# Masked token layer with a streamed weight: finer load groups for x and the mask, and small loads issued later

**Profile.** The page is one execution under the profiler, slowest core; times in us unless marked ns, Lnnn a source line. Parts: engine busy times, 40 slices in busy tenths (PEclk is TensorE's granted clock), DMA queues, the critical chain, the costliest instruction groups (busy, mean ns, idle before and its releaser), DMA issues.

```text
span 222.5 us, 3930 instructions
## 1 busy us (share of the span) xinstructions
PE 183.4 (82%) x1465; PEld 90.2 (41%) x1465; DVE 173.0 (78%) x281; ACT 61.5 (28%) x145; POOL 39.4 (18%) x68
## 2 busy tenths in 40 slices
PE   0168468779899999999899898999997697999970
PEld 0011111122222432344333136326786345999960
DVE  0448779999998999999999948695884774788840
ACT  1000000000001429722110003698421303677740
POOL 7920000000001010000000002010007150466651
PEclk9999995999999999999999999999999589999998
DMA  6899999999999999999999708930001013220000
GB/s 173 315 407 422 421 423 423 415 424 420 420 403 409 411 409 405 401 416 371 418 424 421 290 1 289 430 134 6 0 7 36 12 49 77 68 78 26 15 27 0
DMA packets 13007, 57.29 MB, mean 257 GB/s; under 512 B 2656, under 2 KB 5378, under 8 KB 7740
## 3 DMA queue, kind: packets, MB, share of 16 engines
q1 hardware_dynamic: 10964, 54.85, 62.1%
q0 software_dynamic: 1088, 2.12, 2.8%
q10 hardware_dynamic: 936, 0.08, 0.3%
HBM read 52.47 MB, written 5.02 MB: 258 GB/s over the span
## 4 chain that ended last, share of the span: by engine, by line
PE 34%; DVE 33%; DMA 16%; issue 9%; SPq 3%; POOL 2%; ACT 1%; DVEq 0%; POOLq 0%
DVE ring L704 19%; DMA ring<-in_w_main 14%; PE bank L1301 6%; PE bank L1311 6%; PE bank L1051 5%; PE bank L1102 3%; DVE cum L877 2%; PE bank L1234 2%; PE bank L1212 2%; PE bank L1165 2%; PE bank L1181 2%; PE bank L1148 2%; PE bank L1188 2%; DVE att L914 1%; POOL sorted_rows L518 1%
## 5 line engine op out<-in xcount | busy, mean ns | idle before, releaser
L1051 PE MATMUL bank<-ring,xT 128*64 128x512 f32 (+1 forms) x320 | 82.0, 644 | 25.5 <-DVE ring L704 15.3
L704 DVE TENSOR_TENSOR ring<-ring,maskt 128x2048 f32<-128x2048 f32 (+1 forms) x39 | 85.6, 2228 | 9.9 <-DMA ring<-in_w_main 9.8
L1051 PEld LDWEIGHTS bank<-ring,xT 128*64 128x64 f32 (+1 forms) x320 | 20.8, 143 | 79.0 <-DVE ring L704 37.4
L569 ACT ACTIVATE hraw<-bank 128x512 f32<-128x512 f32 x2 | 1.2, 597 | 83.9 <-DVE stats L708 83.9
L525 POOL DMA_DIRECT2D h_rows<-hraw x4 | 2.4, 608 | 114.6 <-ACT hraw L569 114.6
L535 POOL DMA_INDIRECT out_tower<-kraw,ks x15 | 17.0, 1137 | 19.9 <-DVE kraw L1019 11.4
L667 ACT ACTIVATE cum<-bank,att 128x128 f32<-128x128 f32 x60 | 17.2, 369 | 8.1 <-PE bank L1301 8.0
L1301 PE MATMUL bank<-gl,att 128*128 128x128 f32 x120 | 16.1, 277 | 0.7 <-ACT gl L657 0.6
L1301 PEld LDWEIGHTS bank<-gl,att 128*128 128x128 f32 x120 | 14.6, 192 | 1.3 <-ACT gl L657 1.1
L518 POOL DMA_INDIRECT sorted_rows<-rows,slot_i x8 | 7.8, 971 | 28.4 <-DVE slot_i L790 26.6
L1059 PE MATMUL bank<-restart,ones_bf 128*128 128x512 bf16 x42 | 11.9, 437 | 0.0
(11 more groups left out here) (158 smaller groups left out, 211.4 us busy)
## 6 DMA issues: line engine op xcount, KB each, us to landing
ring<-in_w_main SPq DMA_DIRECT2D x38, 1024.0 KB, 12.5
sorted_rows<-zero_rows SPq DMA_DIRECT2D x4, 726.0 KB, 16.3
ring<-in_w1b SPq DMA_DIRECT2D x1, 2064.0 KB, 8.1
ring<-in_w SPq DMA_DIRECT2D x1, 2048.0 KB, 13.7
maskt<-in_m_main SPq DMA_DIRECT2D x3, 512.0 KB, 13.0
xT<-in_x_t SPq DMA_DIRECT2D x1, 1248.0 KB
ring<-in_w_main SPq DMA_DIRECT2D x2, 512.0 KB
ks<-sorted_rows SPq DMA_DIRECT2D x15, 66.0 KB, 1.8
```

Source lines behind the costliest of these rows:

```text
L704: nc.vector.tensor_tensor(v[:, r:r + step], v[:, r:r + step], m, ALU.mult).then_inc(masked, 1)
L1051: mm = nc.tensor.matmul(sums(half)[s * B:(s + 1) * B, :], xT[0:k, t, :], v[0:k, i, s * NU:(s + 1) * NU, :], start=(t == GT - 1), stop=(t = ...
```

**Starting point.**

- median of 3 runs: 224.26 us (223.83 to 225.04)
- profiled execution, its own time: 224.2 us
- its span in the trace: 222.5 us
- busy: PE / DVE / ACT / POOL: 82% / 78% / 28% / 18% of the span
- DMA read from HBM / written: 52.47 MB / 5.02 MB
- chain that ended last: PE / DVE / DMA / issue: 34% / 33% / 16% / 9%

**Task.**

```python
def tok(x, weight, bias, mask):          # x 64x5000, weight 16x5000x128, mask 5000x128
    W = weight * mask[None, :, :]
    return jnp.einsum('bg,egp->bep', x, W) + bias[None, :, :]

h = tok(x, weight, bias, mask)           # 64 x 16 x 128
h = h + attn(layernorm(h), gamma, w_qkv, b_qkv, w_a, b_a, w_out, b_out)
h = h + ffn(layernorm(h), Ws, bs, W1, b1, W2, b2)    # 8 experts, one for each row
```

**Patch.** x is loaded in three groups instead of one, and the mask in five groups with other borders; they are issued behind chunks 0, 2 and 5 (x) and 0, 1, 3, 6 and 11 (mask). The first chunk now holds tile 0 and the short rest tile, and not tile 38 and the rest tile; the loads of the rest tile have a semaphore of their own. PE waits for each group of x when it needs it. ACT loads its function table first, waits until DVE has masked two chunks, and only then issues its small loads. DVE builds its constants at chunk 5 instead of 3, and what needs the small loads (the bias parts on DVE, a small product on PE) moves from chunks 3 to 11 to chunks 12 to 17.

```diff
-MASK_GROUPS = ((0, 2), (2, 10), (10, 18), (18, 26), (26, 38))
+MASK_GROUPS = ((0, 3), (3, 7), (7, 15), (15, 27), (27, GT))
+MASK_AT = (0, 1, 3, 6, 11)
+X_GROUPS = ((0, 5), (5, 15), (15, GT))
+X_AT = (0, 2, 5)
...
-            ts = (GT - 1, GT) if c == 0 else range(TC * (c - 1), TC * c)
+            ts = (0, GT) if c == 0 else range(TC * c - 1, TC * c + 1)
...
+            def load_x(g):
+                t0, t1 = X_GROUPS[g]
+                sp.dma_start(xT[:, t0:t1, :], x_main[:, t0:t1, :]).then_inc(x_in[g], 16)
+
+            def load_rest():
+                sp.dma_start(chunk_view(0)[0:KREM, 1, :, :], w_rest[0]).then_inc(rest_in, 16)
+                sp.wait_ge(ones_in, 2)
+                sp.dma_start(maskt[0:GREM, GT, :], m_rest).then_inc(rest_in, 16)
+                sp.dma_start(xT[0:GREM, GT, :], x_rest).then_inc(x_in[0], 16)
 
             for n in range(2 * NCH):
                 load_chunk(n)
-                if n < len(MASK_GROUPS):
-                    load_mask(n)
+                if n in MASK_AT:
+                    load_mask(MASK_AT.index(n))
                 if n == 0:
-                    sp.dma_start(xT[0:GREM, GT, :], x_rest).then_inc(x_in, 16)
-                    sp.dma_start(xT[:, 0:GT, :], x_main).then_inc(x_in, 16)
+                    load_rest()
+                if n in X_AT:
+                    load_x(X_AT.index(n))
...
         def _(act):
+            act.preload_act_table_set("natural_log_exp_and_others")
+            act.wait_ge(masked, 2)
             for dst, src in ((gamma_sb[:], gamma), (bq_sb[:], bq), (bk_sb[:], bk), (ba_sb[:], ba), (ws_sb[:], w_s),
                              (bs_bc[:], b_s.broadcast_to([P, NX]))):
                 act.dma_start(dst, src).then_inc(small_in, 16)
...
             for n in range(NCH):
-                if n == 3:
+                if n == 5:
                     constants()
-                if 6 <= n < 10:
-                    bias_parts(n - 6)
-                if n == 11:
+                if n == 12:
+                    bias_constants()
+                if 13 <= n < 17:
+                    bias_parts(n - 13)
+                if n == 17:
...
                 pe.wait_ge(masked, n + 1)
+                if half == 0:
+                    pe.wait_ge(x_in[x_group(c)], 16 * (1 + (x_group(c) == 0)))
...
-            pe.wait_ge(x_in, 32)
             for n in range(NCH):
-                if n == 5:
+                if n == 14:
```

More of the change, by code:

```diff
@@ L216, in build @@
         mask_in = [sem(f"mask_in{i}") for i in range(len(MASK_GROUPS))]
-        x_in = sem("x_in")
+        x_in = [sem(f"x_in{i}") for i in range(len(X_GROUPS))]
+        rest_in = sem("rest_in")
         ones_in = sem("ones_in")
@@ L301, in rows_of, with x_group @@
         def rows_of(c):
-            ts = (GT - 1, GT) if c == 0 else range(TC * (c - 1), TC * c)
+            ts = (0, GT) if c == 0 else range(TC * c - 1, TC * c + 1)
             return [(t, P if t < GT else KREM) for t in ts]
         def slot_in_count(n):
[L308 to L311, removed]
+            return 16 * (n // NSLOT + 1)
         def mask_group(c):
-            return next(g for g, (t0, t1) in enumerate(MASK_GROUPS) if c == 0 or t0 <= TC * (c - 1) < t1)
+            return next(g for g, (t0, t1) in enumerate(MASK_GROUPS) if TC * c < t1)
+        def x_group(c):
+            return next(g for g, (t0, t1) in enumerate(X_GROUPS) if TC * c < t1)
         def chunk_view(n):
@@ L387, in load_chunk @@
                 if c == 0:
-                    sp.dma_start(v[:, 0, :, :], w_main[half, :, GT - 1, :, :]).then_inc(s, 16)
-                    sp.dma_start(v[0:KREM, 1, :, :], w_rest[half]).then_inc(s, 16)
+                    sp.dma_start(v[:, 0, :, :], w_main[half, :, 0, :, :]).then_inc(s, 16)
+                    if half:
+                        sp.dma_start(v[0:KREM, 1, :, :], w_rest[half]).then_inc(rest_in, 16)
                 else:
-                    t0 = TC * (c - 1)
+                    t0 = TC * c - 1
                     sp.dma_start(v, w_main[half, :, t0:t0 + TC, :, :]).then_inc(s, 16)
@@ L548, in _ @@
             act.dma_start(bias_f[:, BO], b_out.broadcast_to([3 * NX, D])).then_inc(bias_in, 16)
-            act.preload_act_table_set("natural_log_exp_and_others")
             act.wait_ge(small_in, 16 * 6)
@@ L688, in mask_chunk @@
                 if half == 0:
-                    g = mask_group(c)
-                    dve.wait_ge(mask_in[g], 48 if g == 0 else 16)
+                    dve.wait_ge(mask_in[mask_group(c)], 16)
                 if c == 0:
-                    for r, k in enumerate((P, KREM)):
-                        t = GT - 1 + r
+                    for r, (t, k) in enumerate(rows_of(c)):
+                        if r:
+                            dve.wait_ge(rest_in, 32 + 16 * half)
                         ins = nc.vector.tensor_tensor(v[0:k, r, :, :], v[0:k, r, :, :],
@@ L734, in constants, with bias_constants @@
                     link(nc.vector.tensor_single_scalar(row_token[:, t, :], tok[:], u * UB * E + half * EH, ALU.add))
+            def bias_constants():
                 dve.wait_ge(small_in, 16 * 6)
@@ L1052, in multiply_chunk @@
                                               v[0:k, i, s * NU:(s + 1) * NU, :],
-                                              start=(t == GT - 1), stop=(t == GT - 2), tile_position=(0, s * B))
+                                              start=(t == 0), stop=(t == GT - 1), tile_position=(0, s * B))
                 mm.then_inc(used, 1)
```

**Outcome.** Run time went up by 0.97%.

The changed kernel takes 226.46 us (median of 9 runs, 225.33 to 227.53), against 224.26 us before: a ratio of 1.0097, 95% interval 1.0076 to 1.0118. It is slower by 2.2 us, where 223.7 us and a range up to 225.2 us were predicted. The profiled execution took 226.12 us, with a span of 224.1 us instead of 222.5 us.

A forecast was written before the change was run, and what follows sets the result against it. The prediction took the DMA weight stream as the bound, counted the earlier product and later bias work as nothing, and gave the start 0.6 us: 224.26 - 0.6 = 223.7 us, range 221.8 to 225.2.

The forecast's parts named there:

- The DMA sets the pace while the weight streams: Weight stream, 28 to about 123 us: DMA engines 90% or more busy at some 415 GB/s, and all later work waits on it.
- The bias work vanishes in 9.58 us of slack: VectorE's later bias work, some 5 us, should cost nothing because VectorE waited 9.58 us for the last chunk's landing.
- An earlier start of VectorE is worth nothing: At the start: an earlier first product only frees slots earlier for a full queue moving the same bytes; worth nothing by itself.
- The tiny packets are deferred, not removed; 0.6 us to win: ScalarE's 936 packets cost 0.66 us again later; the change gets a fifth of the start's 3.1 us shortfall, 0.6 us.
- the tiny packets caused most of the 1.28 MB: Opposite surprise at the start: tiny packets cause most of the shortfall, about 2 us come off, 222.2 us; no separate chance given.
- Finer groups and late loads cost 1.3 us, 225.6 us: Slower way: shorter packets and deferred loads disturbing a full queue cost 1.3 us, giving 225.6 us; slower overall had chance 0.17.

**Why the prediction was wrong.**

**The main cause.** The change moves work on VectorE that takes 5.1 us (the split and joining of the bias rows) from chunks 6 to 9 to chunks 13 to 17 of the first half. There VectorE has no idle time left until the half ends; in its place it now waits 6.0 us for data ahead of chunks 6 to 12. Its lead of 3.31 us at chunk 12 does not cover that, so the statistics with which the layer norm of the first half begins start at 71.42 instead of 69.64 us. Most of that passes on to the end: the statistics of the second half start 1.39 us later, the span of the profiled execution is 1.6 us longer, and the median 2.2 us (226.46 against 224.26 us; the last 0.6 us are not traced). Moving only this work, with a small product of TensorE that goes with it, to chunks 8 to 11 of the changed kernel brought the time to 223.72 us, 0.999 of the time before (0.9962 to 1.0018); having it late and not early, with the new groups and early small loads in both kernels, cost 3.0 us (224.65 to 227.66 us).

**"The DMA sets the pace while the weight streams": half right.** In the first half it sets a floor: with the new groups alone chunks land 2.49 us apart, and in none of seven kernels (before, changed and five variants) did the mask of the last chunk start before 64.33 us. In the second half it does not. From the statistics of the first half to those of the second it takes 63.25 to 63.9 us in all seven, whatever the DMA's rate (338 GB/s from 105 to 120 us where the small loads were put back at the start, 418 with the bias work at chunks 8 to 11): that stretch is work of VectorE and TensorE, masks and the attention of the first half. DMA engines at 90% and more in slices of 2.6 us did not show that the queue was full. In slices of 0.6 us the rate fell to 246 and 191 GB/s near 102 us even in the kernel before, and there the busy share fell too, to 8 and 4 tenths.

**"The bias work vanishes in 9.58 us of slack": the step that failed.** The prediction had the size of the later bias work right (5 us by its estimate, 5.1 us measured) and put its cost at nothing, since VectorE was to wait 9.58 us for the last chunk anyway. The chunk was the last but one, and the 9.58 us were read as time in which VectorE waited. In the chain of waits that piece runs from the release of the slot (116.31 us) to the landing of the chunk (125.9 us), most of which the chunk spent in the queue. In the meantime VectorE masked without a break until 123.24 us and then one more chunk; its idle time was 0.19 us ahead of this chunk, and 1.0 us ahead of the last three chunks together (0.19, 0.19 and 0.64). So at most 1.0 us could be taken up, not 9.58. The kernel before with 2.8 us of extra VectorE work at chunks 17 and 18 took 3.1 us longer (227.16 us, against 224.06 us for the kernel before beside it), where slack would have given nothing.

**"An earlier start of VectorE is worth nothing": right.** The reason given was that the same bytes come through a queue that is full. In the first half that held: from 30 to 60 us the DMA moved 419 to 422 GB/s both before and with the new groups alone. With these VectorE masked chunk 5 earlier (24.80 instead of 29.26 us), then waited for data at every chunk from 12 on, and the half ended at 69.88 us, as before (69.64). What the prediction did not say is that the kernel before had just caught up with the stream at the last chunk of the half. The kernel took 0.4% longer (0.1 to 0.7%), which no trace here explains.

**"The tiny packets are deferred, not removed; 0.6 us to win": the sign was right.** Deferring the loads, with their use late in both kernels, is a gain: the changed kernel takes 226.46 us, and 227.66 us with the loads back at the start. Chunk 12 lands 1.53 us earlier with late loads (46.46 against 47.99 us). In the first 15 us the rate is 335 instead of 285 GB/s, which is 0.75 MB; in the next 15 us it is 386 instead of 420, which gives 0.51 MB back. That leaves 0.24 MB, about 0.6 us at 420 GB/s; why the landing moved by more is not settled. The prediction also named the chance that the tiny packets caused most of the 1.28 MB that the start falls short of the full rate: 0.75 MB is more than half of it, but two thirds of that were paid again later. The gain could not be had, since what uses the loads was moved behind the last idle time of VectorE.

**"Finer groups and late loads cost 1.3 us, 225.6 us": the way to the slower side that the prediction named.** The measured 226.46 us lies nearer to it than to the forecast, but not for that cause: the new groups alone took 224.65 us, and the late loads were a gain.

**The sum.** Taken one after the other, by differences of medians: the new groups +0.4 us (224.26 to 224.65; +0.6 us against the 224.06 us taken beside it), late use +3.0 us (to 227.66), late loads -1.2 us (to 226.46), together +2.2 us. The times come from two series of runs, whose medians of the kernel before differ by 0.2 us, so each term is good to a few tenths. The prediction had 0.6 us of gain at the start, half of what the late loads gave, and 0 for the late use, which is the term that decided.

**What to carry to other kernels.**

A long DMA piece in a chain of waits is the time from the issue to the landing, not idle time of the engine that follows: read the slack from the idle time ahead of that engine's instruction, and from whether it was busy meanwhile. Put an engine's side work where the engine waits for data. Where it has no idle time left before the next stage begins, each microsecond of side work is a microsecond of delay: here two added steps of 1.4 us each lengthened the way to the next stage by 2.97 us. When loads are deferred, defer what uses them no further than the loads need.

**What the runs showed of the hardware.**

Small loads cost the stream far more than their bytes: 936 packets, 0.08 MB in all, lowered the rate from 335 to 285 GB/s over the first 15 us, as much as 0.75 MB of stream, and from 420 to 386 GB/s over the next 15 us when they were issued from 11.2 us on. The kernel before shows the first with the old groups, too (288 GB/s, and 335 with the loads deferred). They also wait for the stream themselves: issued at the start of the changed kernel, the six loads of vectors landed 4.1 to 7.1 us after their issue; issued later, beside the full queue, 8.1 to 17.9 us.

The Trainium skill, in "DMA: Bandwidth & Descriptors" under "Issuing engines are not separate DMA queues", says that transfers begun by different engines end up on the same 16 DMA engines and interleave there. The trace agrees: loads that ScalarE issues slow the stream that SyncE issues, 386 against 420 GB/s.
